# A graph network and expert kernel: the source histogram's operands exchanged, the layer moments moved, registers loaded in eights

**Profiler page.** One profiled execution on the slowest core, in us unless ns is written; L12 is line 12 of the kernel. 1 busy time (PEld: TensorE's weight loads), 2 busy tenths in 40 slices (PEclk: granted clock), 3 DMA queues, 4 the chain that ended last, 5 costly groups with the idle time before them and its releaser, 6 DMA issues. The chain is left out here.

```text
span 6349.9 us, 62721 instructions
## 1 busy us (share of the span) xinstructions
PE 4765.0 (75%) x21371; PEld 4243.0 (67%) x21372; DVE 1741.4 (27%) x4967; ACT 1035.1 (16%) x3208; POOL 3310.6 (52%) x3456
## 2 busy tenths in 40 slices
PE   7977777777777777788987777777677777766992
PEld 7966766666776667666655766676567666664661
DVE  4565433333411111133453111111211111151005
ACT  3430222222322222212222000000100000011220
POOL 0001677777577777720005777776377777712004
PEclk5558555555655555577995555555655555568996
DMA  2021333333333333310003333333233333312212
GB/s 63 1 68 56 92 107 107 107 107 107 106 106 106 106 105 105 105 42 20 0 0 118 105 105 105 105 105 90 89 105 105 106 105 105 105 48 68 80 60 87
DMA packets 266789, 542.23 MB, mean 85 GB/s; under 512 B 77730, under 2 KB 154176, under 8 KB 266496
## 3 DMA queue, kind: packets, MB, share of 16 engines
q0 software_dynamic: 164448, 450.98, 24.6%
q1 hardware_dynamic: 95780, 81.15, 4.1%
q10 hardware_dynamic: 6268, 6.40, 0.3%
HBM read 483.27 MB, written 55.01 MB: 85 GB/s over the span
## 5 line engine op out<-in xcount | busy, mean ns | idle before, releaser
L507 POOL DMA_INDIRECT WORK<-tab,SRC x3328 | 3157.1, 949 | 1809.6 <-issue 1008.9
L684 PE MATMUL PSA<-XIN,WORK 128*128 128x64 f32 x11648 | 2668.0, 424 | 987.3 <-DMA WORK<-tab,SRC 748.2
L684 PEld LDWEIGHTS PSA<-XIN,WORK 128*128 128x128 f32 x11648 | 2538.3, 330 | 1117.2 <-DMA WORK<-tab,SRC 824.7
L1298 DVE TENSOR_TENSOR ACC<-ACC,PSA 128x128 f32 x832 | 238.5, 287 | 2616.8 <-PE PSA L684 2616.6
L951 ACT ACTIVATE XIN<-XIN,NRM 128x64 f32<-128x64 f32 x1456 | 386.8, 336 | 836.4 <-DVE XIN L1281 707.3
L684 PE MATMUL PSA<-XT,WORK 128*128 128x64 f32 x1664 | 381.5, 424 | 139.5 <-DMA WORK<-tab,SRC 105.9
L684 PEld LDWEIGHTS PSA<-XT,WORK 128*128 128x128 f32 x1664 | 362.9, 330 | 158.0 <-DMA WORK<-tab,SRC 120.5
L633 PE MATMUL PSA<-ACC 128*128 128x49 f32 x1664 | 355.2, 413 | 16.3 <-DMA WC<-in_L_gnn_Wp 16.3
L633 PEld LDWEIGHTS PSA<-ACC 128*128 128x128 f32 x1664 | 355.1, 333 | 16.7 <-issue 16.7
L1281 DVE TENSOR_TENSOR XIN<-IOTA,DST 128x256 f32<-128x256 int16 x728 | 309.8, 426 | 159.7 <-issue 146.4
L592 POOL DMA_INDIRECT XIN<-slots_y,IDY x49 | 74.0, 1511 | 497.4 <-DMA slots_y<-WORK 477.6
(11 more groups left out here) (239 smaller groups left out, 3037.8 us busy)
## 6 DMA issues: line engine op xcount, KB each, us to landing
WORK<-tab,SRC POOLq DMA_INDIRECT x3328, 2.8
tab<-WORK SPq DMA_DIRECT2D x196, 128.0 KB, 1.8
ACC<-in_L_ffn_w SPq DMA_DIRECT2D x16, 1024.0 KB
slots_x<-WORK SPq DMA_DIRECT2D x4, 2048.0 KB
ACC<-slots_x SPq DMA_DIRECT2D x8, 896.0 KB
slots_y<-WORK SPq DMA_DIRECT2D x8, 896.0 KB
X<-in_x ACTq DMA_DIRECT2D x1, 6144.0 KB
out_x<-X SPq DMA_DIRECT2D x6, 896.0 KB
```

Of the source, the lines that this page charges most:

```text
L507: po.indirect_dma_start(out=ROWS[c % (RS_ * Q)][:, 0:width], out_offset=None, in_=tab[:, :], in_offset=bass.IndirectOffsetOnAxis(ap=SRC[:, ...
L684: last = pe.matmul(PS[KC * h + c][:, 0:W], rows[:, c * P:(c + 1) * P], chosen[:, j * W:(j + 1) * W], start=(j == 0), stop=(j == Q - 1))
L1298: return ve.tensor_tensor(both, both, two[:, :, 0:W], ALU.add)
```

**Starting point.**

| | before |
|---|---|
| time, median of 3 runs | 6350.66 us (6349.77 to 6350.76) |
| profiled execution: its own time / its span | 6351.63 us / 6349.9 us |
| PE, PEld busy | 4765.0 us (75%), 4243.0 us (67%) |
| DVE, ACT, POOL busy | 1741.4 us (27%), 1035.1 us (16%), 3310.6 us (52%) |
| span by the 40 slices | about 159 us each; slices 1 to 4 hold all up to the first gather layer |
| PEclk of slices 1 to 5 | 8, 5, 5, 5, 8 (tenths of full speed) |

**Task.**

```python
# src, dst: 106250 edges over 6250 nodes, dst sorted; x: 6250 x 256 (L0_gnn, L0_ffn, L1_gnn, L1_ffn follow one another)
h = (x - mean(x)) / sqrt(var(x) + 1e-5)                      # over the 256 columns of a node
deg_out = segment_sum(edge_weight, src, num_segments=6250)   # the source histogram
deg_in  = segment_sum(edge_weight, dst, num_segments=6250)
norm    = edge_weight * rsqrt(deg_out[src] * deg_in[dst] + 1e-12)
h6 = relu(segment_sum((h @ W6)[src] * norm[:, None], dst) + b6)
h7 = relu(segment_sum((h6 @ W7)[src] * norm[:, None], dst) + b7)
x  = x + h7 @ Wp + bp
# L0_ffn; then a graph layer pair normalised by dinv = rsqrt(count of edges into the node + 1); then L1_ffn
```

**Modification.** The source histogram's operands are exchanged: HIW (49 columns) is loaded and LO (128 columns) streamed, so that its sum stands transposed and is copied and transposed at the end. ScalarE weights all eight HI of a batch, and begins when HI is there. The moments are taken one tile a batch from batch 26 on, between the one-hots. The histogram's wait for the projection weights goes. In the degree loop one register load serves eight groups, and the selections have three buffers and are made one batch further ahead. The 49 products that turn the counts into a column go: the counts are stored to memory and loaded back transposed, and used after the first gather layer. Buffers move for it, the sums are cleared at once, and the first gathers begin after the windows are known.

```diff
+FIRST = NBT // 4
...
-        carve(NPW - at[0])
-        DEGROW = ACC[0:2, 0:NPW]
         S_HI, S_LO = carve(EC), carve(EC)
         LO, HI, HIW = (carve(2 * HB * width) for width in (P, NT, NT))
+        STATS, DEGT = carve(6 * NT), carve(P)
         assert at[0] <= KC * NPW
-        SDG = XIN[:, 512:512 + 2 * HB * W]
+        SDG = XIN[:, 0:3 * HB * W]
 
         ROWS = [WORK[:, j * ROW1:(j + 1) * ROW1] for j in range(RS_ * Q)]
         DEGO = WORK[:, 0:RS_ * Q * ROW1].rearrange("p (j w) -> p j w", w=ROW1)
         DIB = WORK[:, RS_ * Q * ROW1:RS_ * Q * ROW1 + NPW]
         DIB_END = DIB[:, NP:NPW]
...
+        DEGROW = DIB[0:2, :]
...
-        META = WORK[:, RS_ * Q * ROW1:RS_ * Q * ROW1 + 2 * EC]
+        META = WORK[:, 3 * U * D:3 * U * D + 2 * EC]
...
+            sp.wait_ge(s_din, 1)
+            sp.dma_start(count_d, DEGROW[1:2, 0:NP]).then_inc(s_cst, 16)
+            sp.wait_ge(s_cst, 16)
+            with nc.allow_non_contiguous_dma(reason="6272 elements, once"):
+                sp.dma_start(CNT[:, :], count_d.rearrange("a (t p) -> p (a t)", p=P)).then_inc(s_cld, 16)
             store_table(TAB2, tab2)
...
-            po.wait_ge(s_hs, 1)
+            po.memset(DEGROW, 0.0).then_inc(s_accz, 1)
             po.wait_ge(s_metad, 32)
-            po.memset(DEGROW, 0.0).then_inc(s_accz, 1)
-            po.wait_ge(s_hp, NBT)
-            po.memset(SUMS[:, 1:2, :], 0.0).then_inc(s_accz, 1)
+            po.wait_ge(s_dgt, 1)
+            po.wait_ge(s_var, 1)
+            po.memset(SUMS[:, :, :], 0.0).then_inc(s_accz, 1)
             table_stored(TAB1)
             po.wait_ge(s_dost, 16)
-            gather_edges(0, tab1, ROW1, range(RS_))
-            po.wait_ge(s_dibd, ND)
-            po.wait_ge(s_cc, 1)
-            po.memset(SUMS[:, 0:1, :], 0.0).then_inc(s_accz, 1)
-            gather_edges(0, tab1, ROW1, range(RS_, NGR))
+            po.wait_ge(s_span, 1)
+            gather_edges(0, tab1, ROW1)
...
-            pe.wait_ge(s_w, 48)
-
-
-            hsrc = PS[0][:, 0:NT]
+
+
+            hsrc = PS[0][0:NT, 0:P]
             for b in range(NBT):
                 pe.wait_ge(s_hs, b + 1)
                 pe.wait_ge(s_hw, b + 1)
-                pe.wait_ge(s_hv, b + 1)
                 for j in range(HB):
                     k = b % 2 * HB + j
-                    last = pe.matmul(hsrc, LO[:, k * P:(k + 1) * P], HIW[:, k * NT:(k + 1) * NT],
+                    last = pe.matmul(hsrc, HIW[:, k * NT:(k + 1) * NT], LO[:, k * P:(k + 1) * P],
                                      start=(b == 0 and j == 0), stop=(b == NBT - 1 and j == HB - 1))
                 last.then_inc(s_hp, 1)
+            pe.wait_ge(s_dg, 1)
+            pe.transpose(PS[5][:, 0:NT], DEGT[0:NT, :], IDN[0:NT, 0:NT]).then_inc(s_dgt, 1)
 
...
                 degree_sums(PS[1 + g % 4][0:2, 0:W], EWO[:, 2 * Q * g:2 * Q * (g + 1)],
-                            SDG[:, g % 4 * Q * W:(g % 4 + 1) * Q * W]).then_inc(s_dp, 1)
+                            SDG[:, (g // 2 % 3 * HB + g % 2 * Q) * W:(g // 2 % 3 * HB + g % 2 * Q + Q) * W]).then_inc(s_dp, 1)
...
             pe.wait_ge(s_din, 1)
+            pe.wait_ge(s_w, 48)
             for g in range(ND):
                 w = P * min(4, NT - 4 * g)
                 if g >= 2:
                     pe.wait_ge(s_dibd, g - 1)
                 pe.matmul(PS[5 + g % 2][:, 0:w], SELA[:, :], DEGROW[:, g * 4 * P:g * 4 * P + w], start=True,
                           stop=True).then_inc(s_dib, 1)
-            for t in range(NT):
-                last = pe.matmul(PS[7][:, t:t + 1], DEGROW[:, t * P:(t + 1) * P], IDN[0:2, 1:2], start=True, stop=True)
-            last.then_inc(s_cc, 1)
-
             more, turn = pe.alloc_register("more_windows"), pe.alloc_register("wide_rows")
             pe.reg_mov(more, 1)
...
-                ac.wait_ge(s_hs, b + 1)
+                ac.wait_ge(s_hh, b + 1)
                 if b >= 2:
                     ac.wait_ge(s_hp, b - 1)
-                for j in range(HB - 2):
+                for j in range(HB):
                     k, c = b % 2 * HB + j, HB * b + j
                     last = ac.activation(HIW[:, k * NT:(k + 1) * NT], HI[:, k * NT:(k + 1) * NT], ACT.Copy,
...
-                onehots(HI, S_HI, b, NT).then_inc(s_hs, 1)
-                onehots(LO, S_LO, b, P)
-                two = slice((b % 2 * HB + HB - 2) * NT, (b % 2 + 1) * HB * NT)
-                ve.wait_ge(s_hs, b + 1)
-                ve.tensor_tensor(HIW[:, two].rearrange("p (j n) -> p j n", n=NT),
-                                 HI[:, two].rearrange("p (j n) -> p j n", n=NT),
-                                 EW[:, HB * b + HB - 2:HB * (b + 1)].rearrange("p (j a) -> p j a", a=1)
-                                 .to_broadcast([P, 2, NT]), ALU.mult).then_inc(s_hv, 1)
-
-            ve.wait_ge(s_x, 32)
-            settle()
-            loop(0, NI, 3, moments)
+                onehots(HI, S_HI, b, NT).then_inc(s_hh, 1)
+                onehots(LO, S_LO, b, P).then_inc(s_hs, 1)
+                t = b - FIRST
+                if 0 <= t <= NT:
+                    if not t:
+                        ve.wait_ge(s_x, 32)
+                    settle()
+                    if t < NT:
+                        step(ve.bn_stats(STATS[:, 6 * t:6 * t + 6], X[:, t * D:(t + 1) * D]))
+                    if t:
+                        step(ve.bn_aggr(MV[:, 2 * t - 2:2 * t], STATS[:, 6 * t - 6:6 * t]))
+
...
+            ve.tensor_copy(DEGT[0:NT, :], PS[0][0:NT, 0:P]).then_inc(s_dg, 1)
+            ve.wait_ge(s_dgt, 1)
             ve.tensor_copy(DOX[:, :].rearrange("p (t c) -> p t c", c=4)[:, :, 0:1],
-                           PS[0][:, 0:NT].rearrange("p (t a) -> p t a", a=1)).then_inc(s_deg, 1)
+                           PS[5][:, 0:NT].rearrange("p (t a) -> p t a", a=1)).then_inc(s_deg, 1)
...
+            def first_nodes(g):
+                return nc.values_load_multi_w_load_instructions(
+                    BASE[0:1, g:g + RS_], engines=(ENG.DVE,), min_val=0, max_val=N,
+                    skip_runtime_bounds_check_because="nodes")[1]
+
             def load_window(g):
-                ve.reg_mov(base_of[g % RS_], first_node(g))
+                if g % RS_ == 0:
+                    firsts[g // RS_] = first_nodes(g)
...
-                return a_node(ve.snap(base_of[g % RS_]))
+                return firsts[g // RS_][g % RS_]
...
-                    SDG[:, b % 2 * HB * W:(b % 2 + 1) * HB * W].rearrange("p (j n) -> p j n", n=W),
+                    SDG[:, b % 3 * HB * W:(b % 3 + 1) * HB * W].rearrange("p (j n) -> p j n", n=W),
...
-            degree_selection(0).then_inc(s_sd, 1)
-            load_window(0)
+            for b in range(2):
+                degree_selection(b).then_inc(s_sd, 1)
             for g in range(NGR):
-                if g + 1 < NGR:
-                    load_window(g + 1)
-                first = window_of(g)
-                if g % 2 == 0 and g + 2 < NGR:
+                load_window(g)
+                if g % 2 == 0 and g + 4 < NGR:
                     if g >= 2:
                         ve.wait_ge(s_dp, g)
-                    degree_selection(g // 2 + 1).then_inc(s_sd, 1)
+                    degree_selection(g // 2 + 2).then_inc(s_sd, 1)
                 ve.wait_ge(s_dp, g + 1)
                 if g:
                     ve.wait_ge(s_da, g)
-                add_degrees(1 + g % 4, first).then_inc(s_da, 1)
+                add_degrees(1 + g % 4, window_of(g)).then_inc(s_da, 1)
             ve.wait_ge(s_da, NGR)
             wide_degrees()
             ve.sem_inc(s_din, 1)
-            ve.wait_ge(s_cc, 1)
-            ve.tensor_scalar(CNT[:, :], PS[7][:, 0:NT], 1.0, 1e-12, ALU.add, ALU.max).then_inc(s_cnt, 1)
             ve.wait_ge(s_dibd, ND)
             sum_weighted()
 
 
             ve.wait_ge(s_par, 144)
+            ve.wait_ge(s_cld, 16)
+            ve.tensor_scalar(CNT[:, :], CNT[:, :], 1.0, 1e-12, ALU.add, ALU.max).then_inc(s_cnt, 1)
             ve.wait_ge(s_root, 1)
```

More of the change, by code:

```diff
@@ L26 @@
 NBT = NC // HB
+FIRST = NBT // 4
+assert FIRST + NT < NBT
 NG = -(-NE // (P * P)) * P // Q
@@ L88, in gnn_ffn @@
     meta_d = nc.dram_tensor("meta_d", [2, EC], f32).ap()
+    count_d = nc.dram_tensor("count_d", [1, NP], f32).ap()
     tab1_v = tab1.rearrange("(t p) d -> p t d", p=P)
@@ L246, in gnn_ffn @@
         s_meta, s_metad, s_metal = sem("chunk_ends_ready"), sem("chunk_ends_stored"), sem("chunk_ends_loaded")
-        s_hs, s_hw, s_hv, s_hp = (sem("source_onehots"), sem("weighted_source_onehots"),
-                                  sem("last_source_onehots_weighted"), sem("source_onehots_used"))
+        s_hh, s_hs, s_hw, s_hp = (sem("high_source_onehots"), sem("source_onehots"),
+                                  sem("weighted_source_onehots"), sem("source_onehots_used"))
+        s_dg, s_dgt = sem("outgoing_degrees_copied"), sem("outgoing_degrees_transposed")
         s_sd, s_dp, s_da = sem("degree_selection"), sem("degree_sums"), sem("degree_sums_added")
@@ L251, in gnn_ffn @@
```

(20 more changed lines are left out.)

**Predicted.** TensorE at clock 0.50 was taken to set the histogram's pace, and GpSimd to feed unchanged gather layers. Savings of 110 + 28 + 10 + 22 + 21 - 5 = 186 us gave 6165 us, range 6120 to 6235.

**After the run.** Run time went down by 2.5%.

The changed kernel takes 6191.73 us (median of 8 runs, 6185.32 to 6195.49) against 6350.22 us for the kernel before, run beside it (8 runs): a ratio of 0.9751, 95% interval 0.974 to 0.9761, or 158.5 us less. The forecast was 6165 us, 6120 to 6235.

What follows compares the result with a forecast made beforehand.

Steps and rivals of the forecast that it cites:

- The likeness to the degree loop: Histogram: loading 49 and streaming 128 columns resembles the degree loop, so full clock and at most 131 ns a record.
- The slower case: Histogram: clock stays at 0.50, a record costs 262 ns, the stage 436 us, the kernel about 6375 us; chance of slower 0.04.
- The circle over two buffers: Histogram: HI, eight weightings, products and hand-overs take 4.7 us for two batches, 245 us for 104, saving 110 us.
- The small terms: Outside the histogram's 110 us: moments 28, earlier start 10, degree loop 22, count products 21, less 5 for friction.
- The separate moments: Between histogram and deviation: their 28 us vanish into the histogram.
- The earlier start without the wait for weights: Before the histogram: regains about 10 of the 16 us that TensorE waits for weights.
- The degree loop: Deeper selections and fewer register loads take some 0.2 us off each of 104 pairs of groups, 20 to 25 us.
- The count products: Behind the spreading: the 49 products, 21 us in series, leave the path.
- The friction of the added copy, transpose and moments: Cost of these additions to the changed kernel: perhaps 5 us.
- The gather layers, fed by GpSimd, should not change.: Gather layers: GpSimd feeds them, so no change in their time was expected.

**Why the forecast held, and where 27 us went.**

**The main cause.** The histogram ran at half TensorE's clock while the engine was never idle, and the change made it run at the full clock. Its 1664 records fell from 213 to 122 ns, at a granted clock of 1.00 in place of 0.50 (2.4 GHz in place of 1.2), and the stage from 355.2 to 242.5 us, 112.7 of the 158.5 us that the kernel won. The exchange saves nothing at the same clock: for its first 4.7 us the changed histogram was still at 0.50, and its records started 213 ns apart, as before the change; from the rise of the clock on they started 111 ns apart. With the operands alone put back, the changed kernel took 6303.73 us in place of 6191.73, with the histogram again at 355.2 us. With the exchange alone, the kernel before took 6213.77 us in place of 6350.27. And in this stage the streamed side decides the clock: with the wide operand loaded as before and the streamed one padded with zeros from 49 to 128 columns, the kernel took 6196.94 us, the records 128 ns, at a clock of 1.00. The narrow load as such brings little: that kernel is within 5.2 us of the changed one. What came with the exchange had a price: with the exchange alone the stage took 215.9 us, so the new feeding, with all eight weightings on ScalarE and the moments between the one-hots, made it 26.6 us longer, about as much as the moments' removal won behind it (25.4 us, below). All that is not the exchange added 22 us net.

The Trainium skill, "TensorE: Matmul & The Clock Gate", section "What's actually happening", says that the gate goes by how busy TensorE has been recently. By that rule, read with the profile's busy time, the histogram before would have run at 2.4 GHz; the trace differs, with TensorE busy 50.00 of 50 us from 100 to 150 at 0.50 before, and 41.78 of 50 at 1.00 after, and the measurement decides.

**The likeness to the degree loop held, in part by luck.** The forecast took the full clock from a stage that streams 64 columns behind loads of 2, and bounded a record by twice that stage's 66 ns, at 131; 122 was measured. It did not say which side of the product makes the likeness, and another stage spoke against it: the gather layers also stream 64 columns, behind loads of 128, and stood at 0.50 (before, 700 to 750 us, TensorE busy 36.46 of 50). So the streamed width alone does not settle the clock; with 128 streamed it was 1.00 behind loads of 49 and of 128, and where between 49 and 128 it turns was not tried.

**The slower case was mispriced.** Had the clock stayed at 0.50, the forecast said, a record would cost 262 ns, twice 131, and the histogram 436 us. The first 23 records of the changed histogram ran at 0.50 and cost 213 ns, which would have left the stage at about 355 us (an estimate from these). Nor does its sum come out: 81 us more and 54 back on 6350 is 6377, and 6427 with the 50 us for a stalled start of the gathers that it names, where it says 6375.

**The circle over two buffers held.** The forecast took the pace of the exchanged histogram from a chain that runs around its two buffers: one-hots HI, eight weightings, products and hand-overs, 2.35 us a batch and 245 us in all. The stage took 242.5 us from its first product to the end of its last, 2.33 a batch: 112.7 us less than before, where 110 had been forecast.

**The small terms, whose misses cancelled.** The separate moments, put at 28 us behind the histogram, gave 25.4 between the last product and the first normalised tile. The earlier start without the wait for weights, put at 10 us, gave 6.4. The degree loop was to gain some 0.2 us in each of 104 pairs of groups, 20 to 25 us, and gave 33.2: it fell from 171.1 to 137.9 us. By the rows of 50 us a pair went from 1.48 to 1.28 us (101 and 117 VectorE instructions, three a pair), which is 21 us and as forecast; the other 12 were not. Before, the loop had a stretch at a clock of 0.50 while the tables were stored and the first gathers ran (470 to 490 us: 21 VectorE instructions in 20 us, against 20 in 10 us near its end); after, the same traffic met it at 1.00. That the deeper buffers did this was not tried. The count products, put at 21 us, gave 18.9 on the way from the loop to the first layer. The friction of the added copy, transpose and moments, put at 5 us, came to 9.0, nearly all of it something else: a VectorE conversion that stood still for 8.4 us under GpSimd's clearing, which the change had made one piece of 10.66 us. With the histogram's 112.7 these make the 187.6 us by which the first gather that waits for a buffer stands earlier in the trace; 186 had been forecast, and the nearness is luck where 12 us that nobody forecast cover what the others fell short.

**The step that failed: "The gather layers, fed by GpSimd, should not change."** They lengthened by 24.9 us, which is most of the 27 us between the 6165 us forecast and the 6191.73 measured. In the first, VectorE multiplies selections by degrees once a group. Before, a register load of about 0.3 us stood ahead of that work in each group, and the multiply mostly began 0.10 to 0.35 us into a gather (169 of 203), which then kept its 0.95 us or grew little. With one load for eight groups it came earlier against GpSimd's beat of 1.25 us, and in 149 of 203 groups it was running when a gather began; that gather then mostly took 1.02 to 1.12 us in place of 0.95. The 800 gathers went from 1002.1 to 1019.9 us. With one load a group put back in this layer alone, they took 1001.9 and the kernel 6171.21 us; with the loads of eight kept and the multiply issued behind the next addition, 1003.2 and 6172.29 us. So GpSimd sets this layer's pace, as forecast, but VectorE sets GpSimd's, through the moment at which one instruction runs.

The Trainium skill, "GPSIMD Engine Reference", section "8. Key points", says that GpSimd shares its SBUF interfaces with VectorE and contends with VectorE instructions "in a 2-port perf mode or with two SBUF inputs". The trace agrees: the multiply has two inputs in SBUF, and gathers of over 1.02 us went from 10 to 150 when it moved.

**What is open.** The other three layers are longer by 2.2, 2.4 and 2.5 us. Each has 25 to 27 steps from gather to gather of over 1.3 us where there were 6 or 7, about as many as its 26 loads of eight registers, each of which takes 0.6 us where a single one takes 0.3. With the exchange alone, and single loads everywhere, it was 6 to 8 such steps; the loads alone were not tried in these layers. Some 3 us more between the layers have no cause shown.

**What to carry to other kernels.**

Read the granted clock of the stage beside TensorE's busy share: an engine that is busy throughout may be at half its clock. In a product with one wide and one narrow operand, try the wide one as the streamed one, and price both orders at both clocks from rows of stages with similar shapes. When the clock changes within a stage, compare the same instruction on both sides of the change: that prices the clock without a further run. And where GpSimd's gathers set the pace, work taken off VectorE can cost time: look at which part of a gather its next two-input instruction meets, and shift that by the order of the instructions.

**What the runs showed of the hardware that was not expected.**

- Products of 49 streamed columns behind loads of 128 stayed at a clock of 0.50 with TensorE busy all the time; 79 columns of zeros more, and the same loads took 193 ns in place of 333, and the kernel 106.8 us less.
- At a clock of 0.50 these 32-bit records started 213 ns apart in all three shapes: 128 columns loaded and 49 streamed, 49 and 128, 128 and 128. At 1.00 the last two started 111 and 113 ns apart (medians).
- A gather's 0.95 us grew, mostly to 1.02 to 1.12 and at most to 1.19, when a VectorE multiply of 0.42 us with both inputs in SBUF was running at its start in the changed kernel, and stayed within 0.96 when the multiply began up to 0.25 us behind its start. Begun 0.3 to 0.55 us behind, it made gathers of 0.98 to 1.18 us in the changed kernel (26), but of 0.94 to 1.01 with the multiply issued behind the addition (22), so later starts have no single rule here.
- A VectorE conversion of 0.27 us took 8.63 us while a GpSimd clearing of 10.66 us ran, and both ended within 0.2 us of each other. It took 8.5 to 8.6 us in all five kernels with that clearing, and 0.27 in the two without.
- The profile's granted clock can be wrong for a stretch ahead of the first record of the clock: one run had none before 411 us, and its windows showed 1.00 where the loads of the histogram took 333 ns, as at 0.50.
